# Staging slots, small reciprocals carried through DRAM, loads in pieces, and a mask moved to VectorE in an attention and feed-forward layer

## The chip, the cores and the metric

One core of one Trainium2 chip. The metric is the device time of one execution in microseconds (us), the median of three runs. TensorE does matmuls, VectorE (DVE in the rows) elementwise work and reductions, ScalarE (ACT) activations and copies, GpSimd (POOL) masks and some subtractions. SyncE (SP) issues nearly all DMAs, in program order: an instruction of its queue that waits holds up all that stand behind it.

## The reference

One layer over x of shape 4 x 256 x 512 in float32: attention with 32 heads of 16 and 8 key heads, causal, then a residual and a layer norm; a gated feed-forward part with integer rounding; a residual and a layer norm.

```python
q = (x @ Wq + bq)...; k = (x @ Wk + bk)...; v = (x @ Wv + bv)...
scores = jnp.einsum('bhqd,bhkd->bhqk', q, k) * scale
scores = scores + mask                     # -inf above the diagonal
attn = jax.nn.softmax(scores, axis=-1)
x = _layernorm(x + (einsum('bhqk,bhkd->bhqd', attn, v)... @ Wo + bo))
gate, up = x / 128 @ w_gate.T, x / 128 @ w_up.T
inter_q = trunc(clip(silu(gate) * up * 128, -128, 127))
x = _layernorm(x + trunc(clip(inter_q @ w_down.T * 128, -128, 127)))
```

## The kernel before, in words

float32 precision comes from splitting each operand into a rounded high part and the rest, a low part, and multiplying high by high, high by low and low by high: three matmuls for one. So each "chunk" (128 columns of a projection for a half, that is 512 tokens) is 12 matmuls of 512 columns (L482 stands for nearly all matmuls, since one helper issues them).

The work goes in halves (two sequences each). For a half there are six chunks: one of keys (K), one of values (V), four of queries. `SEQ` is their order; the first five are made up front, the others at fixed steps (`CHUNK_AT`). A chunk of keys or queries goes to a staging slot: ScalarE writes its high part (`high`, tile chunk_hi), VectorE its low part (`low`, chunk_lo), and SP's DMAs spread both over the partitions of KT or QT, where high and low parts stand in neighbouring rows, so that one matmul does all products (`stack_k`: 12 DMAs, `stack_q`: 3). There are two slots, so a third chunk waits until the DMAs of the first have landed (`slot_free`).

Then come 32 steps s, one for each key head and sequence; 16 belong to a half. The engines run one loop over i, and at i:

- TensorE: S0(i), the scores of the first 128 queries (four heads, first 128 keys) in bank 0; S1(i), those of the second 128 queries in banks 1 and 2; ST(i-6), the transposed scores with the maxima taken off; PV(i-8), probabilities times values, and sums of the probabilities by a column of ones; then a chunk if one is due at i.
- VectorE: M0(i), one maximum over bank 0 for all four heads (L927); a `low` part, if a chunk was made; M1(i), two maxima over banks 1 and 2 (L935).
- Every four steps (a unit) the maxima are transposed (L563), split into high and low rows (L942, L944) and sent to QT by SP, and ST of the unit needs them there (`max_in`).
- ScalarE: exponentials of ST, and a copy of PV's result to o_cols; GpSimd: the causal mask on the probabilities.
- Every unit, SP fetches outputs and sums to o_raw and o_sum (`outputs`; a sum is there 16 times, once for each element of a head), VectorE takes the reciprocal of o_sum, multiplies (L951, L953, `normalise_o`, at i = 14, 18, 22, 26, 30, 34, 38 and at the end), ScalarE and GpSimd split the product.

S0 of step s+1 waits for M0 of step s, since bank 0 is single; S1 likewise for M1. In S0 the mask is a matmul of later_keys by the identity, added in bank 0 ahead of the scores.

At i = 23 SP loads the output weights (1 MB) in one piece, then b_o and the tokens x (2 MB) in one, and at i = 26 the first two slices of the feed-forward weights (768 KB each). From i = 32 on the output projection runs (`project`), then a layer norm, and from there the feed-forward part, whose code is the same in both kernels.

Of the kernel before, what the change touches and what calls it, by code (L numbers as in the profile page):

```python
# [25 lines left out]
def layer(nc, xT, x_tok, w_qkv, b_qkv, w_o, b_o, w_gate_up, w_down, out):  # L26
# [48 lines left out]

    ctx = ExitStack()
    with ctx:
# [103 lines left out]
        x2_in, b_cols_in, bo_in, wo_in, x1_in = sem("x2_in"), sem("b_cols_in"), sem("bo_in"), sem("wo_in"), sem("x1_in")  # L181
# [10 lines left out]
        q_in = [sem("q_in0"), sem("q_in1")]  # L192
# [5 lines left out]
        o_in = [[sem(f"o_in{par}{gi}") for gi in range(2)] for par in range(2)]  # L198
        sum_inv, o_norm, o_hi_done, o_lo_done = sem("sum_inv"), sem("o_norm"), sem("o_is_hi"), sem("o_is_lo")
# [23 lines left out]

        def slot_free(engine, n):

            if n >= 2:
                half, m = STACKED[n - 2]
                if m == K:
                    engine.wait_ge(k_in[0], 96 * (half + 1))
                    engine.wait_ge(k_in[1], 96 * (half + 1))  # L230
                else:
                    dc = QCHUNK.index(m)
                    engine.wait_ge(q_in[dc % 2], q_landed(half, dc))

        def q_landed(half, dc):

            return 48 * (dc // 2 + 1) if half == 0 else 96 + 64 * (dc // 2 + 1)
# [881 lines left out]
```

## Time and profile before

| | us |
|---|---|
| median of three runs | 370.35 (368.98 to 370.83) |
| the profiled execution | 370.55 |
| its span (first to last instruction) | 368.6 |
| TensorE busy in the span | 328.7 (89%) |
| VectorE busy | 219.7 (60%) |
| ScalarE, GpSimd busy | 149.2, 129.7 |

Busy is the time in which an engine had an instruction running; matmuls overlap in a pipeline, so that busy time is no measure of how full TensorE is. A row of a timeline is: start, length, engine, line, operation, output <- inputs, shapes, count, and in brackets the idle time ahead of it with what ended it. SPq is an instruction in SP's queue: its length is the issue alone, not the transfer.

### The profile page before, as it was taken

The numbers are of one execution on the slowest core, as the hardware profiler recorded it, in microseconds if no ns is written. First come the engines' busy times: TensorE is split into PE (matmuls) and PEld (weight loads), VectorE is DVE, ScalarE is ACT, GpSimd is POOL, SyncE is SP. The second block draws the span as 40 slices with busy tenths as digits, with TensorE's granted clock in tenths as the row PEclk, the third lists the DMA queues.
The fourth block names the chain that finished last, engine by engine and source line by source line (L and its number), as shares of the span: only waits on it lengthen the run. The fifth ranks groups of instructions, "written<-read, shape, count | busy, mean of one in ns | idle before, by whom it ended". The sixth has DMA issues, their size and how long they took to land.

```text
span 368.6 us, 5291 instructions
## 1 busy us (share of the span) xinstructions
PE 328.7 (89%) x1896; PEld 248.6 (67%) x1896; DVE 219.7 (60%) x382; ACT 149.2 (40%) x280; POOL 129.7 (35%) x96
## 2 busy tenths in 40 slices
PE   7875799997979777799898899999999999999992
PEld 3553476665647444567577778888888888888882
DVE  5706758458595937937668683453354354357666
ACT  6701235554544635574612363332343342133332
POOL 9800673223242636593406307223444322000000
PEclk9995999998999988999999999999999999999997
DMA  6774214312223991100100402222210200001112
GB/s 182 245 230 177 85 34 155 119 65 86 79 73 134 304 292 38 48 34 29 59 28 2 171 0 87 85 85 85 85 52 34 85 1 0 1 2 57 45 42 85
DMA packets 18781, 32.27 MB, mean 88 GB/s; under 512 B 3016, under 2 KB 5576, under 8 KB 18760
## 3 DMA queue, kind: packets, MB, share of 16 engines
q1 hardware_dynamic: 18184, 30.94, 24.9%
q10 hardware_dynamic: 576, 1.05, 0.9%
q8 instruction: 13, 0.21, 0.2%
q14 instruction: 8, 0.07, 0.1%
HBM read 15.73 MB, written 2.10 MB: 48 GB/s over the span
## 4 chain that ended last, share of the span: by engine, by line
PE 62%; DVE 14%; SPq 8%; DMA 6%; POOL 4%; ACT 3%; issue 3%; DVEq 0%; ACTq 0%; POOLq 0%
PE bank L482 61%; DVE o_sum L951 6%; DMA o_sum<-o_cols 4%; SPq L298 4%; POOL KT L454 2%; DVE neg_max L927 2%; DVE neg_max L935 2%; POOL xT_lo L412 1%; DVE o_raw L953 1%; DMA KT<-chunk_lo 1%; DMA wqkv_raw<-w_qkv 1%; SPq L273 1%; DVE x1T_lo L973 1%; DMA QT<-max_rows 1%; PE bank L563 1%
## 5 line engine op out<-in xcount | busy, mean ns | idle before, releaser
L482 PE MATMUL bank<-x1T_hi,gate_up_hi 128*128 128x512 f32 x176 | 68.6, 390 | 2.0 <-DVE x1T_lo L973 2.0
L482 PE MATMUL bank<-x1T_lo,gate_up_hi 128*128 128x512 f32 x176 | 68.5, 389 | 0.0
L482 PE MATMUL bank<-x1T_hi,gate_up_lo 128*128 128x512 f32 x176 | 68.5, 389 | 0.0
L761 ACT ACTIVATE probs<-bank 128x512 f32<-128x512 f32 x96 | 50.4, 599 | 26.1 <-PE bank L482 26.0
L418 POOL TENSOR_SCALAR_AFFINE_SELECT probs<-probs 128x1024 f32<-128x1024 f32 x32 | 35.1, 1095 | 50.6 <-ACT probs L761 50.5
L440 POOL TENSOR_TENSOR gate_up_lo<-gate_up_raw,gate_up_hi 128x1024 fp32r<-128x1024 f32 x11 | 27.3, 2479 | 65.9 <-ACT gate_up_hi L782 65.9
L1025 DVE TENSOR_TENSOR val<-silu_g,bank 128x512 f32<-128x512 f32 x22 | 15.1, 687 | 54.6 <-PE bank L482 53.6
L482 PE MATMUL bank<-later_keys,identity_bf 128*128 128x256 bf16 (+1 forms) x96 | 31.6, 329 | 17.0 <-DVE neg_max L927 16.6
L482 PE MATMUL bank<-KT,QT 128*128 128x512 f32 (+1 forms) x128 | 41.5, 426 | 1.7 <-DVE neg_max L935 1.7
L935 DVE TENSOR_REDUCE neg_max<-bank 128x2 f32<-128x512 f32 x64 | 40.9, 679 | 0.0
L482 PEld LDWEIGHTS bank<-x1T_hi,gate_up_hi 128*128 128x128 f32 x176 | 33.0, 188 | 9.1 <-issue 2.2
L927 DVE TENSOR_REDUCE neg_max<-bank 128x4 f32<-128x512 f32 x32 | 22.0, 688 | 28.3 <-PE bank L482 28.2
L482 PEld LDWEIGHTS bank<-x1T_hi,gate_up_lo 128*128 128x128 f32 x176 | 33.0, 188 | 6.9
L482 PEld LDWEIGHTS bank<-x1T_lo,gate_up_hi 128*128 128x128 f32 x176 | 33.0, 188 | 6.7
L835 ACT ACTIVATE sign<-val 128x512 bf16<-128x512 f32 x22 | 13.9, 632 | 57.3 <-DVE val L1025 57.3
L482 PE MATMUL bank<-w_down_hi,inter_q 128*128 128x512 f32 (+1 forms) x99 | 35.3, 365 | 0.0
L482 PE MATMUL bank<-w_down_lo,inter_q 128*128 128x512 f32 (+1 forms) x99 | 35.2, 365 | 0.0
L482 PE MATMUL bank<-QT,KT 128*128 128x256 f32 (+1 forms) x128 | 32.3, 375 | 2.6 <-DMA QT<-max_rows 2.6
L482 PEld LDWEIGHTS bank<-later_keys,identity_bf 128*128 128x128 bf16 x96 | 9.4, 98 | 34.4 <-issue 24.4
L951 DVE RECIPROCAL o_sum<-o_sum 128x512 f32<-128x512 f32 x8 | 26.8, 3345 | 6.9 <-DMA o_sum<-o_cols 6.9
L482 PE MATMUL bank<-probs,v_ones 128*32 128x128 f32 (+1 forms) x512 | 28.7, 344 | 1.4 <-ACT o_cols L770 1.4
L482 PEld LDWEIGHTS bank<-QT,KT 128*128 128x128 f32 x128 | 23.6, 203 | 7.6 <-DMA QT<-max_rows 3.0
(99 smaller groups left out, 526.1 us busy)
## 6 DMA issues: line engine op xcount, KB each, us to landing
gate_up_raw<-w_gate_up SPq DMA_DIRECT2D x11, 512.0 KB, 3.4
QT<-chunk_hi SPq DMA_DIRECT2D x16, 256.0 KB
w_down_raw<-w_down SPq DMA_DIRECT2D x11, 256.0 KB, 3.6
KT<-chunk_hi SPq DMA_DIRECT2D x16, 128.0 KB, 2.6
QT<-chunk_lo SPq DMA_DIRECT2D x8, 256.0 KB
o_raw<-o_cols SPq DMA_DIRECT2D x16, 128.0 KB, 2.8
o_sum<-o_cols SPq DMA_DIRECT2D x16, 128.0 KB, 2.9
x<-x_tok SPq DMA_DIRECT2D x1, 2048.0 KB, 15.0
```

What stands on the lines that cost most here:

```text
L273: sp.dma_start(b_cols[:, m:m + 1], col, allow_slow_non_contiguous=True).then_inc(b_cols_in, 16)
L298: sp.dma_start(KT[half][W4 * a + r:W4 * a + W4:4, a, 4 * gh:4 * gh + 4, :].bitcast(F32), src.bitcast(F32)).then_inc(k_in[gh], 16)
L418: nc.gpsimd.affine_select(out=diagonal, in_=diagonal, compare_op=ALU.is_ge, fill=0.0, base=0, pattern=[[0, 2 * REP], [1, P]], channel_mult ...
L440: nc.gpsimd.tensor_tensor(gul[:, slot], gu_raw[:, slot], guh[:, slot].bitcast(F32), ALU.subtract).then_inc(gu_lo, 1)
L454: nc.gpsimd.memset(KT[1][:, :, :, :].bitcast(F32), 0.0).then_inc(kt_zero, 1)
L482: return nc.tensor.matmul(out, lhsT, rhs, start=start, stop=stop, skip_group_check=shared)
L761: nc.scalar.activation(dst, src, ACT.Exp, scale=SCALE).then_inc(exp_done, 1)
L835: nc.scalar.activation(sign[:, k % 2, :], val[:, k % 2, :], ACT.Sign).then_inc(sign_done, 1)
L927: nc.vector.tensor_reduce(dst, bank[0][:, :].rearrange("p (c a k) -> p c a k", c=2, a=2), AX.X, ALU.max, negate=True).then_inc(max0, 1)
L935: nc.vector.tensor_reduce(dst, bank[1 + c][:, :].rearrange("p (a k) -> p a k", a=2), AX.X, ALU.max, negate=True).then_inc(max1, 1)
L951: nc.vector.reciprocal(o_sum[:, par, :], o_sum[:, par, :]).then_inc(sum_inv, 1)
L1025: nc.vector.tensor_tensor(val[:, k % 2, :], silu_g[:, k % 2, :], ffn_bank[2 * k + 1][:, :], ALU.mult).then_inc(val_done, 1)
```

## The change

1. Chunks. The order of queries becomes 3, 0, 1, 2, so that the first query chunk, K and V are neighbouring columns: the first weight load takes 384 columns for each quarter of the contraction instead of 256, the second the other 384 in one DMA instead of two. K, the first query chunk and V are projected together. The first four staged chunks have slots of their own (first_hi, first_lo, in a region not used until later), and two rotating slots follow. Four of the 12 DMAs of the first keys go out from ScalarE's queue, and the first unit needs only the second half of the key heads. The keys of the second half are staged in four pieces, at i = 6 to 9.
2. The mask of S0. The matmul is gone. M0 is now, for each of four heads, a fused add of later_keys, negation and minimum (`tensor_tensor_reduce`), with an accumulator as its result.
3. Reciprocals. For the first five chunks of outputs (`BOUNCED`) SP fetches each sum once (128 x 32 instead of 128 x 512), VectorE inverts those, SP writes them to DRAM, waits for that, and reads them back with each repeated 16 times. The reciprocal comes one step earlier (i = 13, 17, 21, 25, 29), the product two steps later (16, 20, 24, 28, 32). The last three keep the old way, the reciprocal at i = 33, 37 and at the end.
4. Loads. Output weights in four pieces (i = 23, 24), b_o at 22, x in four pieces (i = 25, 26, 29, 30), feed-forward weights at 27 and 28; what uses them comes one step later.

```diff
         def slot_free(engine, n):
-            if n >= 2:
+            if n >= 6:
                 half, m = STACKED[n - 2]
...
-                mm(bank[0][:, :], identity_bf[:, :], later_keys[:, :, :].rearrange("p h k -> p (h k)"), True, False, True)
                 for c in range(2):
...
-                nc.vector.tensor_reduce(dst, bank[0][:, :].rearrange("p (c a k) -> p c a k", c=2, a=2),
-                                        AX.X, ALU.max, negate=True).then_inc(max0, 1)
+                for c in range(2):
+                    for a in range(2):
+                        h, place = 2 * c + a, 8 * a + 4 * gi + 2 * c + b
+                        if s:
+                            dve.wait_ge(max0, REP * s - REP + h + 1)
+                        nc.vector.tensor_tensor_reduce(out=masked_scores[:, h, :], in0=bank[0][:, h * P:(h + 1) * P],
+                                                       in1=later_keys[:, h, :], scale=-1.0, scalar=-MASKED, op0=ALU.add,
+                                                       op1=ALU.min, accum_out=neg_max[:, u, 0, place:place + 1]).then_inc(max0, 1)
...
+            def spread_inverse(ch):
+                sp.wait_ge(sum_inv, ch + 1)
+                sp.dma_start(inverse_sums[ch], sums[:, ch % 2, :]).then_inc(inverse_out, 16)
+                sp.wait_ge(inverse_out, 16 * (ch + 1))
+                sp.dma_start(o_sum[:, ch % 2, :], inverse_sums[ch].unsqueeze(1).to_broadcast([H // 4, HD, HALF])).then_inc(inverse_in, 16)
...
-            def normalise_o(ch):
+            def invert_sums(ch):
                 par = ch % 2
                 for gi in range(2):
                     dve.wait_ge(o_in[par][gi], 32 * (ch // 2 + 1))
-                nc.vector.reciprocal(o_sum[:, par, :], o_sum[:, par, :]).then_inc(sum_inv, 1)
-                dve.wait_ge(sum_inv, ch + 1)
+                s = sums if ch < BOUNCED else o_sum
+                nc.vector.reciprocal(s[:, par, :], s[:, par, :]).then_inc(sum_inv, 1)
+
+            def normalise_o(ch):
+                par = ch % 2
+                if ch < BOUNCED:
+                    dve.wait_ge(inverse_in, 16 * (ch + 1))
...
-            for e in range(UPFRONT):
+            high(0)
+            high(1)
+            act.wait_ge(kt_zero, 1)
+            stack_keys(act, 0, 1, (0, 2))
+            for e in range(2, UPFRONT):
                 high(e)
```

VectorE's queue from M1(13) to M1(15), before: the large reciprocal and its product stand between M1(14) and M0(15).

```order
L935 TENSOR_REDUCE neg_max<-bank 128x2 [waits s1_done] x2
L927 TENSOR_REDUCE neg_max<-bank 128x2x2 [waits s0_done]
L911 SCALAR_TENSOR_TENSOR chunk_lo<-bank,b_cols,chunk_hi 128x512 [waits chunk_is_hi]
L935 TENSOR_REDUCE neg_max<-bank 128x2 [waits s1_done] x2
L951 RECIPROCAL o_sum<-o_sum 128x512 [waits o_in01,o_in00]
L953 TENSOR_TENSOR o_raw<-o_raw,o_sum 128x512 [waits sum_inv]
L927 TENSOR_REDUCE neg_max<-bank 128x2x2 [waits s0_done]
```

The same stretch now. Each M0 is eight instructions, a fused one and an accumulator read for each of four heads (one pair is shown where the next three read alike).

```order
L992 TENSOR_REDUCE neg_max<-bank 128x2 [waits s1_done] x2
L1009 RECIPROCAL sums<-sums 128x32 [waits o_in01,o_in00]
L983 ISA masked_scores,neg_max<-bank,later_keys 128x128 [waits max0,s0_done]
L983 ISA neg_max 128x1
...
L962 SCALAR_TENSOR_TENSOR chunk_lo<-bank,b_cols,chunk_hi 128x512 [waits chunk_is_hi]
```

The small reciprocal now stands ahead of M0(14), and the product has left this stretch; it stands two steps on, behind M1(16).

SP's queue at i = 14, before: the staging of a query chunk, then outputs and sums of a group.

```order
L313 DMA QT<-zeros_53 4x8x256 [waits st_done]
L319 DMA QT<-chunk_hi 32x4x512 [waits chunk_is_hi]
L319 DMA QT<-chunk_hi 32x4x512
L319 DMA QT<-chunk_lo 32x4x512 [waits chunk_is_lo]
L338 DMA o_raw<-o_cols 64x512 [waits o_out]
L339 DMA o_sum<-o_cols 64x512
L328 DMA QT<-max_rows 2x8x256 [waits max_lo,max_hi]
```

And now:

```order
L336 DMA QT<-zeros_53 4x8x256 [waits st_done]
L343 DMA QT<-chunk_hi 32x4x512 [waits chunk_is_hi] x2
L343 DMA QT<-chunk_lo 32x4x512 [waits chunk_is_lo]
L362 DMA o_raw<-o_cols 64x512 [waits o_out]
L365 DMA sums<-o_cols 64x1x32
L372 DMA inverse_sums<-sums 128x32 [waits sum_inv]
L374 DMA o_sum<-inverse_sums 128x1x512 [waits inverse_out]
L352 DMA QT<-max_rows 2x8x256 [waits max_lo,max_hi]
```

Two DMAs have come in between the sums and the next unit's maxima, and the second waits for the first to land.

ScalarE's queue up front, before: the fourth activation waits for the landing of keys.

```order
L744 ACTIVATE chunk_hi<-bank,b_cols 128x512 [waits acc_done,b_cols_in]
L744 ACTIVATE chunk_hi<-bank,b_cols 128x512 [waits acc_done]
L740 ACTIVATE vT<-bank,b_cols 128x512 [waits acc_done]
L744 ACTIVATE chunk_hi<-bank,b_cols 128x512 [waits k_in1,k_in0,acc_done]
L744 ACTIVATE chunk_hi<-bank,b_cols 128x512 [waits q_in0,acc_done]
```

And now:

```order
L793 ACTIVATE first_hi<-bank,b_cols 128x512 [waits acc_done,b_cols_in]
L793 ACTIVATE first_hi<-bank,b_cols 128x512 [waits acc_done]
L281 DMA KT<-first_hi 16x4x512 [waits chunk_is_hi,kt_zero]
L281 DMA KT<-first_hi 16x4x512
L789 ACTIVATE vT<-bank,b_cols 128x512 [waits acc_done]
L793 ACTIVATE first_hi<-bank,b_cols 128x512 [waits acc_done] x2
```

Four DMA issues stand ahead of the values (two of them are shown), and the two activations behind wait for their matmuls alone.

## Rows read from the trace of the kernel before

**Rows 1.** Busy time by stretch: from:to, length, busy time of each engine, clock, DMA.

```profile
0.00:31.30 31.30, 21.34 (x81) 13.34 (x81) 14.33 (x26) 13.76 (x26) 16.63 (x17) 0.93 0.65 203
31.30:64.20 32.90, 29.94 (x162) 20.62 (x163) 23.20 (x40) 10.96 (x21) 16.30 (x9) 0.91 0.34 117
64.20:80.10 15.90, 15.90 (x128) 11.14 (x129) 8.04 (x14) 8.05 (x17) 4.38 (x4) 1.00 0.25 90
80.10:98.20 18.10, 15.74 (x124) 10.74 (x124) 12.80 (x17) 8.67 (x18) 5.66 (x5) 0.91 0.22 77
98.20:115.10 16.90, 14.54 (x123) 9.83 (x122) 12.78 (x17) 8.56 (x18) 5.66 (x5) 1.00 0.23 82
115.10:157.60 42.50, 32.26 (x276) 20.65 (x276) 32.66 (x41) 22.50 (x46) 22.25 (x20) 0.92 0.54 169
157.60:212.90 55.30, 49.77 (x331) 37.99 (x331) 36.01 (x50) 23.67 (x48) 25.14 (x20) 1.00 0.15 54
212.90:368.60 155.70, 149.20 (x678) 124.25 (x678) 79.92 (x179) 53.08 (x88) 33.70 (x18) 0.99 0.14 49
```

**Rows 2.** Timeline of the start: first high parts, first key DMAs, fourth chunk's high part.

```profile
15.43 1.26 ACT L744 ACTIVATE chunk_hi<-bank,b_cols 128x512 fp32r<-128x512 f32 x2
16.15 2.51 SPq L298 DMA_DIRECT2D KT<-chunk_hi  x4
28.67 1.27 ACT L744 ACTIVATE chunk_hi<-bank,b_cols 128x512 fp32r<-128x512 f32 x2 [10.23 <-DMA KT<-chunk_lo]
```

**Rows 3.** Timeline of VectorE, a low part, M1(14), to M0(15).

```profile
81.36 0.74 DVE L911 SCALAR_TENSOR_TENSOR chunk_lo<-bank,b_cols,chunk_hi 128x512 fp32r<-128x512 f32 x1
82.02 1.28 DVE L935 TENSOR_REDUCE neg_max<-bank 128x2 f32<-128x512 f32 x2
83.22 3.34 DVE L951 RECIPROCAL o_sum<-o_sum 128x512 f32<-128x512 f32 x1
...
87.20 0.68 DVE L927 TENSOR_REDUCE neg_max<-bank 128x4 f32<-128x512 f32 x1
```

**Rows 4.** Timeline of TensorE: the mask matmuls beginning S0(13) to S0(16), and ST(8).

```profile
74.47 0.39 PE L482 MATMUL bank<-later_keys,identity_bf 128*128 128x512 bf16 x1
...
80.09 0.39 PE L482 MATMUL bank<-later_keys,identity_bf 128*128 128x512 bf16 x1
...
81.18 0.94 PE L482 MATMUL bank<-QT,KT 128*128 128x512 f32 x4
...
82.84 0.39 PE L482 MATMUL bank<-later_keys,identity_bf 128*128 128x512 bf16 x1
...
88.03 0.42 PE L482 MATMUL bank<-later_keys,identity_bf 128*128 128x512 bf16 x1 [2.36 <-DVE neg_max L927]
```

**Rows 5.** Timeline of VectorE: a split of maxima, a short aggregate, and what follows each.

```profile
73.09 0.41 DVE L942 CAST max_rows<-bank 16x256 fp32r<-16x256 f32 x1 [0.17 <-PE bank L563]
73.53 0.41 DVE L944 TENSOR_TENSOR max_rows<-bank,max_rows 16x256 fp32r<-16x256 f32 x1
73.88 1.27 DVE L935 TENSOR_REDUCE neg_max<-bank 128x2 f32<-128x512 f32 x2
...
168.95 0.18 DVE L964 BATCH_NORM_AGGREGATE mean_var<-stats 128x2 f32<-128x6 f32 x1
169.05 3.33 DVE L951 RECIPROCAL o_sum<-o_sum 128x512 f32<-128x512 f32 x1
```

**Rows 6.** DMA issues: size of each, median us from issue to landing.

```profile
w_down_raw<-w_down SPq DMA_DIRECT2D x11, 256.0 KB, 3.6
...
out<-y SPq DMA_DIRECT2D x8, 256.0 KB, 2.0
```

**Rows 7.** The tile o_sum: landing times of its 16 DMAs.

```profile
DMA to landing us min/median/max: 2.8/2.9/8.6
```

**Rows 8.** Timeline behind the loads: ST(20) on TensorE, the fourth reciprocal on VectorE.

```profile
132.85 1.65 PE L482 MATMUL bank<-QT,KT 128*128 128x512 f32 x4 [2.33 <-DMA QT<-max_rows]
...
136.58 3.35 DVE L951 RECIPROCAL o_sum<-o_sum 128x512 f32<-128x512 f32 x1 [4.84 <-DMA o_sum<-o_cols]
```

More of the change, by code:

```diff
@@ L114, in layer @@
         b_cols = keep("b_cols", [P, 6], F32)
+        sums = keep("sums", [P, 2, 32], F32)
+        inverse_sums = nc.dram_tensor("inverse_sums", [BOUNCED, H // 4, HALF], F32, kind="Internal").ap()
         eps_col = keep("eps_col", [P, 1], F32)
@@ L191, in layer @@
         k_in = [sem("k_in0"), sem("k_in1")]
-        q_in = [sem("q_in0"), sem("q_in1")]
+        q_in = [sem(f"q_in{m}") for m in range(4)]
         s0_done, s1_done, max0, max1 = sem("s0_done"), sem("s1_done"), sem("max0"), sem("max1")
@@ L231, in slot_free, with q_landed, stack_keys @@
                 else:
[L232 to L237, printed above, removed]
+                    engine.wait_ge(q_in[m], q_landed(half))
+        def q_landed(half):
+            return 48 if half == 0 else 48 + 64
+        W4 = 4 * HD
+        def stack_keys(engine, n, gh, rs):
+            half = STACKED[n][0]
+            rows = slice(W4 * gh, W4 * gh + W4)
+            for r in rs:
+                if r == 1:
+                    engine.wait_ge(chunk_lo, n + 1)
+                else:
+                    engine.wait_ge(chunk_hi, n + 1)
+                src = (low_part(n) if r == 1 else high_part(n))[rows]
+                for a in range(2):
+                    engine.dma_start(KT[half][W4 * a + r:W4 * a + W4:4, a, 4 * gh:4 * gh + 4, :].bitcast(F32),
+                                     src.bitcast(F32)).then_inc(k_in[gh], 16)
         def down_part(n):
@@ L541, in scores0 @@
                 if s:
[L542 to L543 removed]
+                    pe.wait_ge(max0, REP * s)
                 for c in range(2):
[L545 removed]
+                    last = mm(bank[0][:, c * T:(c + 1) * T], QT[:, pairs_of(s) + c, keys], KT[half][:, :, g, keys], c == 0, c == 1, True)
                 last.then_inc(s0_done, 1)
@@ L624, in _ @@
             for c in range(C):
-                pe.wait_ge(w_hi, 2 * (c + 1))
-                pe.wait_ge(w_lo, 2 * (c + 1))
+                pe.wait_ge(w_hi, 3 * (c + 1))
+                pe.wait_ge(w_lo, 3 * (c + 1))
                 pe.wait_ge(x_hi, c + 1)
                 pe.wait_ge(x_lo, c + 1)
-                products(0, c)
-                products(1, c)
-            chunk(2)
+                for e in range(3):
+                    products(e, c)
             chunk(3)
@@ L974, in low_x1 @@
                                         x1h[half][:, :, tok].bitcast(F32), ALU.subtract).then_inc(x1_lo, 1)
-            for e in (0, 1, 3):
-                low(e)
+            low(0)
+            low(1)
+            low(3)
             dve.wait_ge(consts, 5)
```

215 lines of the change are left out of this document (117 added, 98 removed).

## The prediction

> **What bounds the kernel now.** I read the table of stretches first, cut where the work changes hands [rows 1]; its lengths add up to the span, 368.6 us. A (0 to 31.3) ends when VectorE starts M0(0); B (to 64.2) when ST(4) starts; C ends with S0(14), D with S0(18), E with S0(22), F with the last transpose of maxima at i = 32; G holds projection and layer norm; H is the feed-forward part. In H TensorE is busy for 149.2 of 155.7 us, at clock 0.99: nothing in the change reaches it. The time that can be won lies where TensorE stands still, so the reader should look at its busy time beside each length: A 21.3 of 31.3, D 15.7 of 18.1, E 14.5 of 16.9, F 32.3 of 42.5.
>
> Then the timelines, for what each stop waits for. In A the fourth high part waits 10.23 us for the landing of keys, since only two slots exist [rows 2], and behind it stand the low parts and M0(0). In D, E and F the large reciprocal holds VectorE: from 83.22 to 87.20 it does nothing else, M0(15) comes after it, and S0(16) starts at 88.03 after 2.36 us of idle TensorE [rows 3, 4]. In F there is also a collision with the loads: ST(20) waits 2.33 us for its maxima and VectorE 4.84 us for sums, whose landing takes up to 8.6 us where the median is 2.9 [rows 7, 8]. The granted clock is a mean of 0.91 to 0.93 in A, B, D and F, so part of these runs at the lower of its two levels (1.2 for 2.4 GHz), and 1.00 in E, which has a reciprocal too; I count nothing for it.
>
> **Prices.** A step without a chunk takes TensorE 2.75 us (S0(14) at 80.09 to S0(15) at 82.84), with one 5.62 (74.47 to 80.09), so a chunk is 2.87 [rows 4]. ST and PV are 1.66 of a step (81.18 to 82.84). M1 takes VectorE 1.20 (82.02 to 83.22), so one maximum over a bank, and the old M0, 0.60; reciprocal with product 3.98, the product 0.6 of it; a low part 0.66 [rows 3]; a split of maxima 0.79 (73.09 to 73.88) [rows 5].
>
> The mask matmul streams 512 columns. A chunk's matmul of 512 columns is 2.87 / 12 = 0.24 us, so I take 0.22 off each step: 2.53.
>
> The new M0 is four pairs, which no row shows. A PSUM operation of 256 elements starts its successor 0.35 us later [rows 5], one of 512 after 0.60 [rows 3]; on that line 128 elements are 0.22. For the accumulator read I take 0.10, the distance at which an instruction follows the two-element aggregate [rows 5]. A pair is 0.32 and M0 1.28. From below the read is free: 0.22, and M0 is 0.9. From above each instruction pays its full duration: 0.28 (0.41 for 256 elements, less 128 at 1.0 ns, the slope of that line) and 0.18: 0.46, and M0 is 1.84. I keep 1.28, since the rows show instructions overlapping their predecessor's end.
>
> The Trainium skill speaks against this: "VectorE: DVE Perf Modes", section "The DRAIN you can't avoid", says that the next operation doesn't start until the pipeline is empty, and that count of operations is what to save. The rows above disagree in part: the successor of a 0.41 us operation starts 0.35 after it, and the one of 0.18 after 0.10 [rows 5]. By the rule M0 is the upper bound; that is the second rival.
>
> The small reciprocal has 32 elements where 512 took 3.34 [rows 3]: 0.2 by their share, and with the fixed part of the line above (0.10 at no elements) 0.3. The way through DRAM is off VectorE: issue 0.6 (four in 2.51 [rows 2]), landing in DRAM 2.0, issue 0.6, landing 3.6 [rows 6], together 6.8. From below two landings of 2.0, 5.2. From above, beside the loads, one landing of 8.6 [rows 7], 13. It has three steps, over 7.5 us, less the time in which SP is still staging a chunk (four issues); I count 1 us of waiting in a unit, which lies in a step whose chunk gives VectorE 2.87 us of slack.
>
> **Stretch by stretch.**
>
> A. The first two high parts end at 16.69 now [rows 2]; with half the second weight loads issued I take 15.6. Then four issues on ScalarE (2.5), the values' copy (0.6, as a high part), their transposes (0.6, an estimate of mine: a quarter of a chunk's matmuls), chunk 4 (2.87) and its high and low part (0.7 each): M0(0) starts at 23.6. What is late next is chunk 4, not a landing. A gains 7.7; if the loads don't come earlier, 6.6; if the issues overlap the chunk, 9.5.
>
> B. Now VectorE paces: M0 and M1 are 2.48 where they were 1.80, before ST and PV fill TensorE's step. The path is: seven VectorE steps (0, 2, 3, 4, 6, 7, 8; of step 6 only M0), 16.2; two low parts and two splits of maxima on it, 2 x 0.65 and 2 x 0.8; three chunks, 8.6; score matmuls between them, 2.0; ST(3), PV(1), transposes and scores before ST(4), 3.2; a dozen hand-offs of 0.12, 1.4. Sum 34.3, against 32.9. The keys of the second half, in pieces between the maxima, don't hold SP then; today 12 issues in a row stand ahead of the second unit's maxima.
>
> C. One chunk and four steps: three masks save 0.7, three longer M0 cost as much or a little more: 16.1 against 15.9.
>
> D and E. After the chunk VectorE starts M0(14) 0.55 after S0, does three steps (7.4), a low part (0.65) and a split (0.8), with 0.3 of waiting for TensorE: 9.75. Then the rest of S1(17) (0.5), ST and PV (1.66) and the chunk (2.87): 14.8 each, against 18.1 and 16.9. TensorE alone would need 4 x 2.53 + 2.87 + 0.14 = 13.1.
>
> F. Ten steps with no chunk, so VectorE is the bound: 10 x 2.48, two splits 1.6, a low part 0.65, two products 1.2, two small reciprocals 0.6, the start 0.55: 29.4. Scores not ready when VectorE is, and inverses on their way: 2.5. Loads are now spread over about 24 us, so I leave 1.5 of the old 7.2 (2.33 + 4.84) [rows 8]. 33.4 against 42.5.
>
> G and H. The last three reciprocals stay as they are, and the chain behind the last of them with it: 55.3 and 155.7.
>
> Sum: 23.6 + 34.3 + 16.1 + 14.8 + 14.8 + 33.4 + 55.3 + 155.7 = 348.0. Around the span lie 370.55 - 368.6 = 1.95, so 350 us. The profiled execution stands 0.2 above the median of the runs, which I neglect. The gain is about 20: 7.7 from slots, 14.5 in D to F, less 1.6 in B and C.
>
> **Rivals.**
>
> 1. Forecast, 344 to 356: 0.52.
>
> 2. Each VectorE instruction pays its duration, M0 is 1.84. VectorE paces some 20 steps, 20 x 0.56 = 11: 361. For it: eight instructions in place of one; against it: the overlaps in rows 5. 0.17.
>
> 3. Accumulator reads are hidden and TensorE is the bound. D and E 13.1 each and 0.5 of waiting, F 25.7 + 1, C 15.0, B 31: 23.6 + 31 + 15 + 27.2 + 26.7 + 55.3 + 155.7 = 334.5, or 336; halfway cases up to 343. 0.14.
>
> 4. The way through DRAM, or SP behind it, becomes the wait. SP stands in it for 2.0 to 3.4 us in each unit and maxima come behind it. If the landings stretch to 8.6 [rows 7] beside the loads, the products at i = 28 and 32 come some 5 us late each: 350 + 8 to 10, 359. Against it: the maxima of the next unit are not due until two steps later. 0.10.
>
> 5. Slower: the fused operation runs at the pace of a slow VectorE program, as the reciprocal does at 6.3 ns an element (3.34 less 0.10, by 512) where a maximum takes 1. A pair is then 128 x 6.3 + 0.10 + 0.10 = 1.0 us, M0 4.0, a step on VectorE 5.2 and 32 of them with 7 low parts and 8 splits 177: 23.6 + 177 + 211 + 2 = 414. It decides from a pair of about 0.6 us, where 20 x 1.1 us eats the gain. For it: the operation stands in no row. Against it: it is an add and a minimum, no division. 0.05.
>
> 6. The slots change little, because M0(0) then waits for another landing (q_in or the second weights), A stays near 29, and VectorE's longer M0 eats the rest of the gain: near 370. 0.02.
>
> The range reaches to 341 below, leaving out most of rival 3, and to 361 above, leaving out half of rival 2 and rival 5: about 0.2 outside. Half a per cent is about what a measurement of this kernel can tell from no change. Faster by more than that holds 1 to 4: 0.93; within it rival 6: 0.02; slower, rival 5: 0.05.
>
> **What would show it.** In the profile after: M0(0) near 24 us; ST(4) near 58; units of D and E of 14.8; a pair of L983 starting 1.28 us before M1 does; the small reciprocal near 0.3; no wait of TensorE for VectorE over 2 us before i = 25; VectorE busier than TensorE in F, and G and H as long as now. I would be wrong if the pair is far from 0.32, if the products at 16, 20, 24 wait for over 2 us, or if G gets longer because x or weights arrive later.

## The result, and the profile after

| | before | after |
|---|---|---|
| median of the runs | 370.59 us (368.98 to 373.76) | 351.17 us (350.08 to 352.30) |
| the profiled execution | 370.55 | 352.30 |
| its span | 368.6 | 350.5 |
| TensorE, VectorE busy | 328.7, 219.7 | 323.4, 212.5 |

The ratio is 0.947, with a 95% interval from 0.940 to 0.954. The forecast was 350.0. Measured again beside the last group of experiments, the same changed kernel took 349.96 us (348.20 to 351.54, ratio 0.945, 0.940 to 0.950), so a difference of 2 us between two kernels here is read from stretches of their profiles, not from medians. Three kernels among the experiments have one execution over 1.5% above their fastest, and without it their medians are 347.75 (mask on TensorE), 353.38 (whole loads) and 344.07 (fill, x later).

The table of stretches of the changed kernel, cut at the same events as [rows 1] (from:to, length, busy time of each engine, granted clock, DMA):

```profile
0.00:23.86 23.86, 19.39 (x77) 13.26 (x77) 14.68 (x26) 13.66 (x26) 16.51 (x17) 1.00 0.77 235
23.86:58.36 34.50, 31.27 (x157) 21.26 (x156) 24.41 (x109) 10.96 (x21) 16.04 (x9) 0.85 0.35 123
58.36:74.03 15.67, 15.67 (x127) 11.22 (x126) 10.13 (x45) 8.05 (x17) 4.59 (x5) 1.00 0.29 99
74.03:87.83 13.80, 13.80 (x119) 9.52 (x118) 10.88 (x45) 8.56 (x18) 5.67 (x5) 1.00 0.30 103
87.83:101.64 13.81, 13.81 (x119) 9.52 (x118) 10.79 (x45) 8.56 (x18) 5.67 (x5) 1.00 0.30 103
101.64:135.08 33.44, 29.48 (x266) 18.44 (x265) 24.71 (x109) 21.58 (x46) 21.63 (x18) 1.00 0.63 202
135.08:194.70 59.62, 50.74 (x330) 39.15 (x331) 36.94 (x51) 24.41 (x48) 26.37 (x20) 0.97 0.19 63
194.70:350.50 155.80, 149.29 (x678) 124.36 (x678) 79.98 (x179) 53.10 (x88) 33.85 (x18) 0.99 0.14 49
```

| | A | B | C | D | E | F | G | H | span |
|---|---|---|---|---|---|---|---|---|---|
| before | 31.3 | 32.9 | 15.9 | 18.1 | 16.9 | 42.5 | 55.3 | 155.7 | 368.6 |
| predicted | 23.6 | 34.3 | 16.1 | 14.8 | 14.8 | 33.4 | 55.3 | 155.7 | 348.0 |
| after | 23.9 | 34.5 | 15.7 | 13.8 | 13.8 | 33.4 | 59.6 | 155.8 | 350.5 |

D and E are shorter than forecast, and G is longer. A, B and F agree, but in B and F by accident, as will be seen: the price of M0 was wrong, and something that was not counted, or counted too low, made up for it. Four places show this.

```profile
23.86 0.29 DVE L983 CUSTOM_DVE_ANT_0 masked_scores<-bank,later_keys 128x128 bf16<-128x128 f32 x1
24.08 0.08 DVE L983 DVE_READ_ACCUMULATOR2_ANT neg_max<- 128x1 f32 x1
24.08 0.28 DVE L983 CUSTOM_DVE_ANT_0 masked_scores<-bank,later_keys 128x128 bf16<-128x128 f32 x1
...
24.50 0.28 DVE L983 CUSTOM_DVE_ANT_0 masked_scores<-bank,later_keys 128x128 bf16<-128x128 f32 x1
24.71 0.08 DVE L983 DVE_READ_ACCUMULATOR2_ANT neg_max<- 128x1 f32 x1
24.71 1.28 DVE L992 TENSOR_REDUCE neg_max<-bank 128x2 f32<-128x512 f32 x2
```

The read starts together with the next fused operation, and that one starts 0.21 us after its predecessor, although this is busy for 0.28. So M0 ends, for M1, after 0.85 us; [rows 3] has 0.60 for the old one.

Second, VectorE in F, where it now waits for DMAs (in brackets the idle time and what ended it), and TensorE's ST(20) and ST(24); [rows 8] has ST(20) and a reciprocal of before.

```profile
112.22 0.69 DVE L1017 TENSOR_TENSOR o_raw<-o_raw,o_sum 128x512 f32<-128x512 f32 x1 [1.72 <-DMA o_sum<-inverse_sums]
117.68 0.35 DVE L1009 RECIPROCAL sums<-sums 128x32 f32<-128x32 f32 x1 [2.72 <-DMA sums<-o_cols]
...
130.55 0.35 DVE L1009 RECIPROCAL sums<-sums 128x32 f32<-128x32 f32 x1 [2.25 <-DMA sums<-o_cols]
```

```profile
116.93 0.96 PE L532 MATMUL bank<-QT,KT 128*128 128x512 f32 x4 [1.29 <-DMA QT<-max_rows]
...
129.80 0.96 PE L532 MATMUL bank<-QT,KT 128*128 128x512 f32 x4 [0.82 <-DMA QT<-max_rows]
```

The reciprocal itself is short (0.35 us), but VectorE stands 6.7 us before it and before a product.

Third, the fifth way through DRAM, on SP's queue (SPq, issues alone), and the product that waits for it on VectorE:

```profile
128.00 0.43 SPq L380 DMA_DIRECT2D x<-x_tok  x1
...
130.93 0.33 SPq L372 DMA_DIRECT2D inverse_sums<-sums  x1
137.26 0.67 SPq L374 DMA_DIRECT2D o_sum<-inverse_sums  x1
137.97 0.45 SPq L380 DMA_DIRECT2D x<-x_tok  x1
138.53 1.18 SPq L352 DMA_DIRECT2D QT<-max_rows  x2
```

```profile
141.12 0.69 DVE L1017 TENSOR_TENSOR o_raw<-o_raw,o_sum 128x512 f32<-128x512 f32 x1 [4.76 <-DMA o_sum<-inverse_sums]
...
145.22 3.35 DVE L1009 RECIPROCAL o_sum<-o_sum 128x512 f32<-128x512 f32 x1 [1.86 <-DMA o_sum<-o_cols]
```

The write to DRAM has landed only 6.3 us after its issue (130.93 to 137.26), behind the third piece of x and a slice of weights. SP stands for that time, with the last maxima and the next outputs behind it, and VectorE gets to the residual of the first token tile only after the product. From there the whole of G is later: its last reciprocal starts 34.2 us into G (which begins at 135.08), where it started 31.4 us into it before (from 157.60). First after, then before:

```profile
169.30 3.35 DVE L1009 RECIPROCAL o_sum<-o_sum 128x512 f32<-128x512 f32 x1 [2.58 <-DMA o_sum<-o_cols]
```

```profile
189.04 3.35 DVE L951 RECIPROCAL o_sum<-o_sum 128x512 f32<-128x512 f32 x1 [1.56 <-DMA o_sum<-o_cols]
```

Those are about 2.8 us of the 4.3 by which G is longer. The rest is the clock: behind that reciprocal the last projection matmuls follow each other after 0.43 us, at a granted clock of 0.50 from 176 to 179 us, where the clock was 1.00 throughout G before [rows 1]. From that reciprocal to the last low parts of x1T, with which G ends, it takes 22.8 us, where it took 21.2: about 1.6 us.

```profile
176.53 0.63 PE L532 MATMUL bank<-wo_hi,oT_hi 128*128 128x512 f32 x1
176.96 0.63 PE L532 MATMUL bank<-wo_lo,oT_hi 128*128 128x512 f32 x1
```

Fourth, the clock in B: four matmuls of chunk 6 on TensorE's timeline.

```profile
41.42 0.63 PE L532 MATMUL bank<-xT_lo,wqkv_hi 128*128 128x512 f32 x1
41.85 0.63 PE L532 MATMUL bank<-xT_hi,wqkv_hi 128*128 128x512 f32 x1
...
43.48 0.40 PE L532 MATMUL bank<-xT_lo,wqkv_hi 128*128 128x512 f32 x1
43.71 0.39 PE L532 MATMUL bank<-xT_hi,wqkv_hi 128*128 128x512 f32 x1
```

Matmuls of one shape follow each other after 0.43 us and, later in the same chunk, after 0.23. The granted clock from 36 to 42 us is 0.50, the lower of the two levels (1.2 for 2.4 GHz); the rows stand with the experiment below. It is 0.50 from 26 to 29 us as well, in chunk 5. In the 6 us ahead of the second stretch TensorE was busy for 4.6, and within it, up to 39.07, it stands for 1.12 us and waits for M1.

### The profile page after: what moved, and what is told of

The parts are those of the page before. It is cut to its first block, busy times and chain, and to the rows that moved or that the text cites. A ratio compares the mean times of both kernels' runs of the same rounds, so it can differ in the third digit from the quotient of the medians.

```text
span 350.5 us, 5486 instructions
## 1 busy us (share of the span) xinstructions
PE 323.4 (92%) x1864; PEld 246.7 (70%) x1864; DVE 212.5 (61%) x606; ACT 148.9 (42%) x280; POOL 130.3 (37%) x96
## 4 chain that ended last, share of the span: by engine, by line
PE 69%; DVE 9%; DMA 9%; SPq 5%; issue 3%; ACT 3%; ACTq 1%; POOL 0%; DVEq 0%
PE bank L532 68%; DMA sums<-o_cols 3%; DMA inverse_sums<-sums 3%; DMA o_sum<-o_cols 2%; DVE o_sum L1009 2%; DMA wqkv_raw<-w_qkv 1%; DVE neg_max L992 1%; DVE masked_scores L983 1%; SPq L352 1%; SPq L313 1%; ACTq L281 1%; DVE x1T_lo L1037 1%; SPq L362 1%; SPq L302 0%; DVE stats L1136 0%
## 5 line engine op out<-in xcount | busy, mean ns | idle before, releaser
L532 PE MATMUL bank<-KT,QT 128*128 128x512 f32 (+1 forms) x128 | 40.1, 399 | 5.7 <-DVE neg_max L983 2.5
L983 DVE CUSTOM_DVE_ANT_0 masked_scores<-bank,later_keys 128x128 bf16<-128x128 f32 x128 | 29.2, 283 | 17.3 <-PE bank L532 14.5
L532 PEld LDWEIGHTS bank<-x1T_lo,gate_up_hi 128*128 128x128 f32 x176 | 33.1, 188 | 6.8
L532 PE MATMUL bank<-QT,KT 128*128 128x256 f32 (+1 forms) x128 | 29.9, 356 | 2.1 <-DMA QT<-max_rows 2.1
L532 PEld LDWEIGHTS bank<-KT,QT 128*128 128x128 f32 x128 | 21.3, 195 | 14.7 <-DVE neg_max L992 5.0
L532 PE MATMUL bank<-probs,v_ones 128*32 128x128 f32 (+1 forms) x512 | 27.4, 332 | 1.4 <-ACT o_cols L818 1.4
L532 PEld LDWEIGHTS bank<-QT,KT 128*128 128x128 f32 x128 | 22.1, 191 | 6.0 <-DMA QT<-max_rows 2.5
L532 PE MATMUL bank<-xT_hi,wqkv_hi 128*128 128x512 f32 x48 | 20.7, 432 | 1.5 <-DVE xT_lo L949 1.2
L532 PEld LDWEIGHTS bank<-probs,v_ones 128*32 128x32 f32 x512 | 13.5, 109 | 11.2 <-POOL probs L468 1.9
```

Source lines behind the costliest of these rows:

```text
L532: return nc.tensor.matmul(out, lhsT, rhs, start=start, stop=stop, skip_group_check=shared)
L983: nc.vector.tensor_tensor_reduce(out=masked_scores[:, h, :], in0=bank[0][:, h * P:(h + 1) * P], in1=later_keys[:, h, :], scale=-1.0, scala ...
```

## The experiments

All of them change the changed kernel, unless said otherwise. The stretches of their profiled executions, in us, with the granted clock of B and F in brackets:

| | A | B | C | D | E | F | G | H | median |
|---|---|---|---|---|---|---|---|---|---|
| changed | 23.9 | 34.5 (.85) | 15.7 | 13.8 | 13.8 | 33.4 (1.00) | 59.6 | 155.8 | 351.17 |
| changed again | 24.0 | 30.9 (1.00) | 15.7 | 13.8 | 13.8 | 33.5 (.95) | 59.9 | 155.8 | 349.96 |
| six pairs | 24.9 | 35.8 (.86) | 16.3 | 14.6 | 14.6 | 32.7 (1.00) | 58.1 | 157.6 | 356.21 |
| mask on TensorE | 25.3 | 31.4 (.95) | 15.9 | 14.1 | 14.1 | 33.8 (.95) | 59.3 | 155.8 | 348.38 |
| no bounce | 24.4 | 33.0 (.90) | 15.7 | 18.6 | 18.2 | 37.0 (1.00) | 57.5 | 157.4 | 364.07 |
| two slots | 29.1 | 32.9 (.90) | 15.7 | 13.8 | 13.8 | 32.7 (.95) | 57.1 | 157.4 | 355.58 |
| whole loads | 23.3 | 34.3 (.85) | 15.7 | 13.8 | 13.8 | 39.6 (.87) | 54.2 | 157.4 | 353.47 |
| x later | 23.9 | 34.3 (.85) | 15.7 | 13.8 | 13.8 | 33.0 (.95) | 54.2 | 157.4 | 347.48 |
| fill B | 24.2 | 31.2 (1.00) | 15.7 | 13.8 | 13.8 | 33.1 (.95) | 58.5 | 155.8 | 347.61 |
| fill, x later | 24.0 | 31.2 (1.00) | 15.7 | 13.8 | 13.8 | 33.6 (.90) | 53.7 | 155.7 | 345.03 |
| the same, mask on TensorE | 26.3 | 31.4 (1.00) | 15.9 | 14.1 | 14.1 | 32.2 (1.00) | 53.7 | 155.7 | 345.62 |
| fill, x later, later inverse | 23.4 | 31.2 (1.00) | 15.7 | 13.8 | 13.8 | 37.2 (.86) | 58.0 | 157.4 | 352.05 |
| the same, mask on TensorE | 23.9 | 31.4 (1.00) | 15.9 | 14.1 | 14.1 | 35.4 (.95) | 56.9 | 155.8 | 350.78 |

H, whose code is the same in all, lies within 0.2 us of 155.8 or of 157.4; in the kernel with later x the difference lies in its first 11.4 us, at a granted clock of 0.85 (1.00 in the changed kernel).

**What a pair costs, and who paces.** M0 with two of its four pairs done twice, so that it lasts as long as the prediction said.

```diff
+    PAIRS = 6
-                for c in range(2):
-                    for a in range(2):
-                        h, place = 2 * c + a, 8 * a + 4 * gi + 2 * c + b
+                for n in range(PAIRS):
+                    h = n % REP
```

> The changed kernel with two of the four pairs of M0 done twice, so that M0 costs 1.27 us: the price that the prediction gave to four pairs. Theory A (the sums of the prediction hold, only the pair was mis-sized, and a shorter M0 was eaten by what it did not count): D and E 14.8 each in place of 13.8, F longer by 2 to 4, B by 2 to 3, in all 356 to 360 us. Rival (TensorE's own work and other waits hide most of M0's length): D and E 14.2 or less, in all 352 to 354.

```profile
77.11:91.75 14.64, 14.48 (x119) 9.65 (x118) 12.80 (x61) 8.57 (x18) 5.66 (x5) 1.00 0.28 98
91.75:106.39 14.64, 14.50 (x119) 9.65 (x118) 12.62 (x61) 8.57 (x18) 5.66 (x5) 1.00 0.29 97
106.39:139.10 32.71, 30.31 (x266) 18.60 (x265) 29.66 (x149) 22.07 (x48) 20.95 (x19) 1.00 0.63 206
```

356.21 us (ratio 0.960, 0.954 to 0.965), 5 to 6 slower. D and E come out at 14.64, and the prediction's sum for this M0 was 14.8: its arithmetic for the units holds, and only the pair's price was off. F doesn't get longer (32.7), though VectorE has 5.0 us more to do in it: it had 8.7 us of idle time there, 6.7 of them before DMAs. So F is not paced by VectorE's instructions, against both the prediction and the expectation of theory A. That the total lies in theory A's range is in part chance: of the 4.3 us by which the span is longer than the changed kernel's, 2.9 are in A and in H (the clock at its start), which the pairs don't touch, and F and G are shorter.

**The mask back on TensorE.**

```diff
+                mm(bank[0][:, :], identity_bf[:, :], later_keys[:, :, :].rearrange("p h k -> p (h k)"), True, False, True)
...
-                        nc.vector.tensor_tensor_reduce(out=masked_scores[:, h, :], in0=bank[0][:, h * P:(h + 1) * P],
...
+                nc.vector.tensor_reduce(dst, bank[0][:, :].rearrange("p (c a k) -> p c a k", c=2, a=2),
+                                        AX.X, ALU.max, negate=True).then_inc(max0, 1)
```

> The changed kernel with its mask part alone undone: the matmul of later_keys is back in S0 and M0 is one maximum over bank 0. Theory A (a pair of fused operation and accumulator read costs VectorE 0.21 us, M0 0.85, and TensorE paces the units): each step gets the 0.22 us of the matmul back, the units of D and E go from 13.8 to 14.7 each, F grows by 1 to 2, in all 355 to 357 us. Theory B (as predicted, M0 costs 1.28 and VectorE paces): the undone mask gives VectorE 0.68 us a step, D and E end at TensorE's 14.0 or stay, F gets shorter by some 4, in all 344 to 347.

348.38 us (ratio 0.937, 0.931 to 0.942): neither. One unit of its profile:

```profile
72.60:86.71 14.11, 14.11 (x123) 9.69 (x123) 10.28 (x17) 8.56 (x18) 5.67 (x5) 1.00 0.28 101
```

D and E go from 13.8 to 14.1, not to 14.7. From S0 to S0 the four steps of D take 2.76, 2.76, 2.97 and 5.62 us, and 2.52, 2.81, 2.85 and 5.62 without the mask: only the first gives the 0.22 us of a matmul back, and the third 0.12. In the others VectorE's longer M0 must hold TensorE by as much; this is argued, as the idle times there, under 0.2 us, don't name it, but a still longer M0 (above) lengthened the unit at once. Theory A's sign is right for the units and its size too large by two thirds. Theory B's 14.0 for the units is close, but its reason is not: F, which it had 4 us shorter, is 0.4 longer. The time came out lower all the same, with B at 31.4, where the clock was at 0.95. (The profiled execution was one of the longest of this kernel, 351.71 us, with a span 0.7 below the changed kernel's; what made the others shorter, no profile shows.) Hence a third theory, that the clock in B decides more than the mask does; the next kernel tests it.

**Matmuls of zeros in B,** where TensorE waits for VectorE.

```diff
+            def fill(s, count):
+                if s == 1:
+                    pe.wait_ge(chunk_lo, 3)
+                for _ in range(count if 1 <= s <= 5 else 0):
+                    mm(bank[6][:, :], zeros[:, 0:P], zeros[:, :], True, True)
...
+                fill(s, 1)
                 if s:
                     pe.wait_ge(max0, REP * s)
...
+                fill(s, 3)
```

> The changed kernel with matmuls of zeros (one before each S0, three before each S1, of steps 1 to 5) into a free bank, where TensorE waits for VectorE. Theory A (in B TensorE runs chunks 5 and 6 at the lower clock after such waits, which costs about 3 us): granted clock of B near 1.0 in place of 0.85, chunks 5 and 6 near 4 us in place of 5.7, B shorter by 2 to 3, in all 348 to 349.5 us. Rival (the slow matmuls lie beside VectorE's work and cost nothing): clock up, B and the time as before, 351; or the filler itself holds S0 and S1 back, 352 to 353.

347.61 us (ratio 0.938, 0.932 to 0.943), 2.4 to 3.6 below the changed kernel. The same two stretches of 3 us in three executions, first the changed kernel,

```profile
36.00:39.00 3.00, 1.95 (x7) 1.14 (x6) 2.25 (x13) 0.00 (x0) 2.85 (x2) 0.51 0.00 0
39.00:42.00 3.00, 2.93 (x8) 2.02 (x9) 2.65 (x12) 0.00 (x0) 3.00 (x1) 0.50 0.04 11
```

then the changed kernel measured again, with the same program,

```profile
36.00:39.00 3.00, 1.95 (x9) 1.31 (x9) 2.98 (x12) 0.00 (x0) 3.00 (x1) 1.00 0.04 11
39.00:42.00 3.00, 3.00 (x17) 2.31 (x16) 1.33 (x9) 0.69 (x1) 3.00 (x1) 1.00 0.00 0
```

and with the matmuls of zeros:

```profile
36.00:39.00 3.00, 2.56 (x14) 1.35 (x12) 2.81 (x13) 0.00 (x0) 2.85 (x2) 1.00 0.02 7
39.00:42.00 3.00, 3.00 (x17) 2.40 (x15) 1.35 (x5) 0.33 (x1) 3.00 (x1) 1.00 0.01 4
```

One program was at the lower clock here in one execution and not in another, with B at 34.5 and at 30.9; the execution at 1.00 has a wait of 1.05 us for M1 in this place, where the other has 1.12. With the zeros B had a granted clock of 1.00 in each of five profiles and was 31.2 to 31.4 long; without them, and with the mask on VectorE, it was 0.85 to 0.90 in six of seven. Over whole executions the mean granted clock was 0.985 to 0.992 in the six of this kernel, and 0.970 to 0.986 in the ten of the changed kernel. Theory A holds, with a time just under its range: chunk 6 takes 2.8 us with the zeros and 4.0 without (the expectation had 4 and 5.7), and the clock costs B up to 3.6 us (the kernel without a bounce, below, has only the second of the two stretches at 0.50, and a B of 33.0). The Trainium skill, "TensorE: Matmul & The Clock Gate", section "HAM oscillation — how this bites in real kernels", describes a kernel that waits for a DMA behind each group of matmuls, so that every group starts at the lower clock. Chunk 6 agrees in that it starts at 0.50 behind the wait that ends at 39.07; it differs in that the clock had fallen ahead of this wait (0.52 from 36 to 37), and that the same program passed the same place at 1.00.

**The last pieces of x later.**

```diff
-                if i in (29, 30):
-                    load_x1(i - 27)
+                if i == 35:
+                    load_x1(2)
+                    load_x1(3)
```

> The changed kernel with the last two pieces of x loaded at i = 35 in place of 29 and 30; nothing needs them before the loop ends. Theory A (these loads stretched the fifth bounce's landing in DRAM to 6.3 us, and G got 4.3 us longer by it): the landing falls to 2 to 3 us, the product at i = 32 starts near 137 in place of 141.1, G 56 to 57, in all 347 to 349 us. Rival (the feed-forward weights ahead of them are what stretches it): landing over 5, 350 to 352. Second rival (the wait is in SP's order, not in the landing): the product at 139 to 140, in all 350.

347.48 us (ratio 0.937, 0.932 to 0.943). SP's queue, the product, and G:

```profile
131.29 0.58 SPq L372 DMA_DIRECT2D inverse_sums<-sums  x1
135.29 0.67 SPq L374 DMA_DIRECT2D o_sum<-inverse_sums  x1
```

```profile
139.40 0.69 DVE L1018 TENSOR_TENSOR o_raw<-o_raw,o_sum 128x512 f32<-128x512 f32 x1 [3.71 <-DMA o_sum<-inverse_sums]
...
141.55 3.33 DVE L1010 RECIPROCAL o_sum<-o_sum 128x512 f32<-128x512 f32 x1
```

```profile
134.41:188.57 54.16, 49.09 (x330) 37.99 (x331) 37.85 (x51) 24.31 (x48) 27.41 (x21) 1.00 0.22 79
```

G falls from 59.6 to 54.2, below what it was before the change. Of these 5.4 us, 3.9 are the chain up to the last reciprocal, which now starts 30.4 us into G instead of 34.2, and 1.6 the clock at G's end, which is 1.00 here. But H then starts at the lower clock and is 1.6 longer, so that G and H together gain 3.8. The mechanism is theory A's only in part: the landing takes 4.0 us, not 2 to 3, so the slice of weights that is still ahead of it probably has its share, and the product is 1.7 earlier, not 4; at 139.4 it is where the second rival had it. The larger part comes behind it: the sums of the next chunk are there when VectorE wants them (reciprocal at 141.55 in place of 145.22), most likely since the fourth piece of x is not beside them, which was not tested by itself.

**Both together.**

> The changed kernel with both the matmuls of zeros in B and the later pieces of x. Theory A (two separate losses, clock in B and collision in G): the gains of 3.6 and 3.7 us add up, 343 to 345 us, B near 31.2 and G near 54. Rival (a lower clock that is kept out of B comes later, in F or H, as the granted clock of 0.95 and 0.85 there in these two kernels hints): 345.5 to 347.

345.03 us, ratio 0.930 (0.925 to 0.935): the interval lies apart from that of the changed kernel, which neither edit's alone does. The stretches show that B and G keep their gains (31.2 and 53.7); F was at clock 0.90, which speaks for the rival, and the time lies between the two ranges. With the next one it is the fastest kernel of the study, 5 to 6 us under the changed one and 26 under the one before.

**The same with the mask on TensorE** (the two edits above in one kernel).

> As the run before, with the mask back on TensorE. It tells whether the mask part was worth anything once the clock in B is kept up by other matmuls. Theory A (the mask on TensorE costs 0.2 us a step where TensorE paces, less what S1 waits for VectorE anyway: 0.3 for each unit of D and E, measured; it helped only by keeping the clock of B up): slower than the run before by 1 to 2.5 us, 344.5 to 347. Rival (the mask on VectorE is a loss in its own right, by holding S0 and S1 for M0): faster than the run before by 1 or more, 341 to 343.

345.62 us (ratio 0.930, 0.925 to 0.934), no difference that can be measured, where both theories had one of 1 us or more. D and E lose 0.3 each, as in the other pair, and F gains 1.4 at a clock of 1.00 for 0.90. So with mask on TensorE and on VectorE the kernels stand at 348.38 to 349.96 or 351.17, 345.62 to 345.03, and (below) 350.78 to 352.05: this part of the change bought nothing that shows in the time. That the clock is why it was as good as free in F was not tested by itself.

**All large reciprocals back.**

```diff
-    BOUNCED = 5
+    BOUNCED = 0
...
-        return UNIT * ch + UNIT - 1 + LAGV + 2
+        return UNIT * ch + UNIT - 1 + LAGV + (3 if ch < 5 else 2)
...
```

> The changed kernel with all reciprocals of 128 x 512 and none through DRAM; reciprocal and product of the first five chunks of outputs at i = 14, 18, 22, 26, 30 as in the kernel before. Theory A (the reciprocals held the units of D to F, and their way through DRAM gives part of it back in F and G): D and E 16 to 17.5 each, F longer by 3 to 5, G shorter by about 1, in all 358 to 362 us. Theory B (nearly all of the 14.5 us that the prediction gave D to F is the reciprocals'): 363 to 366. Rival (the loads in pieces did most of it): under 355.

364.07 us (ratio 0.982, 0.977 to 0.986), 13 to 14 slower; D, E and F give 4.8, 4.4 and 3.6 of it. The timelines of VectorE and TensorE in D:

```profile
76.24 3.34 DVE L1009 RECIPROCAL o_sum<-o_sum 128x512 f32<-128x512 f32 x1
79.61 0.69 DVE L1017 TENSOR_TENSOR o_raw<-o_raw,o_sum 128x512 f32<-128x512 f32 x1
```

```profile
81.29 1.01 PE L532 MATMUL bank<-KT,QT 128*128 128x256 f32 x3 [2.81 <-DVE neg_max L983]
```

It is the picture of [rows 3, 4]: S0(16) waits for M0(15), and that for the reciprocal. Theory B holds: 12.8 of the 14.5 us that the prediction gave D to F, and of the 16.5 that D to F gained, are the reciprocals'.

**Two staging slots.**

```diff
-            return first_hi[:, n, :] if n < 4 else t_hi[:, n % 2, :]
+            return t_hi[:, n % 2, :]
...
-            if n >= 6:
+            if n >= 2:
```

> The changed kernel with the two rotating staging slots for all chunks; order of chunks, weight loads and staging as changed. Theory A (the slots end the wait of the third high part, and with it most of A's 7.4 us): the high parts of the third and fourth staged chunk wait for landings as before, A 29.5 to 31.5, in all 357 to 359 us. Rival (the three chunks projected together, the wider weight load and the issues on ScalarE's queue did it): A 25 to 27, in all 352 to 354.

355.58 us (ratio 0.957, 0.953 to 0.961), 4.4 to 5.6 slower; A is 29.1. The wait of [rows 2] is back on ScalarE:

```profile
26.43 1.27 ACT L793 ACTIVATE chunk_hi<-bank,b_cols 128x512 fp32r<-128x512 f32 x2 [7.93 <-DMA KT<-chunk_lo]
```

Nearer to theory A, but between the two: of the 7.4 us that A gained, the slots are 5.2 and the rest of the new start 2.2. (A is 23.3 to 24.9 in the kernels with the new start and M0 on VectorE, so both are good to about 1 us.)

**Loads in one piece.**

```diff
-                if i in (23, 24):
...
+                if i == 23:
+                    sp.wait_ge(acc_done, len(SEQ))
+                    sp.dma_start(wo_raw[:, :, :], w_o.rearrange("(c p) n -> p c n", p=P)).then_inc(wo_in[0], 16)
+                    sp.dma_start(x1[:, :, :], x_tok.rearrange("(t p) d -> p t d", p=P)).then_inc(x1_in[0], 16)
+                if i == 26:
+                    weights(0, 0)
+                    weights(1, 1)
...
```

> The changed kernel with output weights and x each loaded in one piece at i = 23 and both slices of feed-forward weights at i = 26, as in the kernel before. Theory A (the pieces are worth what the prediction gave them, 5.7 us, all in F): F longer by 4 to 6, G as now or 1 to 2 shorter, in all 353 to 357 us. Theory B (the pieces only moved the collision out of F into G): F longer by 3 to 4, G shorter by as much, since no x is on its way at the fifth bounce, in all 349.5 to 352.

353.47 us (ratio 0.948, 0.944 to 0.953; the interval overlaps that of the changed kernel). ST(20), and the stretches F and G:

```profile
122.72 1.65 PE L529 MATMUL bank<-QT,KT 128*128 128x512 f32 x4 [7.60 <-DMA QT<-max_rows]
```

```profile
100.87:140.45 39.58, 30.37 (x266) 19.32 (x264) 24.71 (x109) 21.80 (x46) 20.69 (x18) 0.87 0.54 184
140.45:194.63 54.18, 49.04 (x330) 37.99 (x331) 37.22 (x51) 24.43 (x48) 28.25 (x21) 1.00 0.17 60
```

F loses 6.2 and G wins 5.4: the pieces moved the collision from F to G (theory B's mechanism, with larger sizes: the fifth write lands after 2.5 us here). They were worth 0.8 in these two stretches and 2.4 with H, which starts at the lower clock here, so that the total is in theory A's range.

**Reciprocals and products of F one or two steps later,** on top of both edits.

```diff
-        return UNIT * ch + UNIT - 1 + LAGV + 2
+        return UNIT * ch + UNIT - 1 + LAGV + (3 if ch in (3, 4) else 2)
...
-        return inverse_at(ch) + (3 if ch < BOUNCED else 1)
+        return inverse_at(ch) + (4 if 2 <= ch < BOUNCED else 3 if ch < BOUNCED else 1)
...
```

> The kernel with later x and the matmuls of zeros, and besides the reciprocals of the fourth and fifth chunk of outputs one step later and the products of the third to fifth one or two steps later (25, 30, 34 in place of 24, 28, 32); the fifth is spread behind the last maxima. Theory A (in F VectorE stands before sums and inverses that are still on their way, 8 us in all, with TensorE's scores behind it): F 29 to 31.5 in place of 33.6, no wait of VectorE for sums over 1 us before i = 30, in all 340.5 to 343 us. Rival (the landings decide, and the wait comes back at the products or in G): 343.5 to 346.

352.05 us (ratio 0.949, 0.944 to 0.953): 7 us slower, a miss for theory A. TensorE now waits at ST(20), which it reaches earlier (at 110.16 in place of 113.44) and starts at the same time (113.82 without this edit),

```profile
113.55 1.65 PE L533 MATMUL bank<-QT,KT 128*128 128x512 f32 x4 [3.39 <-DMA QT<-max_rows]
```

and SP waits for buffers: its `outputs` of a chunk may only overwrite o_raw when the low part of the chunk two before is done, and that comes behind the later product. The waits of SP (total, times, longest), first with the edit, then without:

```profile
SPq L360 <- POOL oT_lo L475: 20.9, 3, 8.0
```

```profile
SPq L360 <- POOL oT_lo L475: 4.3, 3, 3.0
```

The rival is right that the waits come back, but the time lies far above its range, and what brings them is not the landings that it named: a later product holds SP, and all that SP has behind it.

> As the run before, with the mask back on TensorE. Theory A (with fewer waits in F the 0.2 us of the mask matmul counts in each of its steps too): slower than the run before by 2 to 3.5 us. Rival (it costs 0.3 us a unit in C to E and gives as much back in F, where it keeps the clock up): within 1 us of it.

350.78 us (ratio 0.949, 0.944 to 0.954), 1.3 below the run before: theory A's sign is wrong, and the rival's "within 1 us" is just missed.

**The changed kernel once more,** as the measure for this group.

> The changed kernel as it is, beside the others of this group on one chip, as the measure for them. 350 to 352 us, a ratio of 0.943 to 0.949 to the kernel before. If it comes out under 349, the gains read for the later x and for the matmuls of zeros (3.6 us each) are partly a difference between chips.

349.96 us. It lies 1.2 under the first median, so the gains of the two edits are 2.4 to 3.7 us each, not surely 3.6.

## Why the prediction was right, and where it was wrong

**The total** (350.0 for 351.17) was right, with terms that missed in both directions, so that its closeness is partly luck: measured less predicted is +0.3 in A, +0.2 in B, -0.4 in C, -1.0 in D and in E, 0.0 in F, +4.3 in G, +0.1 in H.

**A, the slots.** Right: M0(0) at 23.86 for 23.6. Late next was chunk 4, as said (its low part ends as M0(0) starts), but the landing of the last query rows is as late: S0(0) waits 0.95 us for it. The slots alone are worth 5.2, where the gain of 7.7 was put down to them.

**The pair.** This step failed: "For the accumulator read I take 0.10". The read costs nothing from start to start; a pair is 0.21, the bound from below, and M0 0.85 instead of 1.28. The Trainium skill has the rule that fits, in "VectorE: DVE Perf Modes", section "Two Vector instructions with no wait between them": an instruction is held until all earlier ones have finished when one of its inputs, or its output, starts in another quadrant of the partitions than the last one in the same memory did, or when the instruction in front of it carries a scalar operand from another quadrant than its other input; an accumulator output makes two instructions, each judged by itself. All of these start at the first partition and have constants for scalars, so that none is held, and 0.21 us from start to start of an operation that is busy for 0.28 agrees. I had weighed the trace against the section on the DRAIN alone (the advice to save on the count of operations stands in the section "Rules for kernel authors" of the same page of the Trainium skill). Rival 2, with M0 at 1.84, falls by the same rows, and rival 5 too.

**D and E.** "does three steps (7.4)" rests on that price; with 2.05 us for a step, VectorE no longer paces, and TensorE is busy for all of 13.8. That is the premise of rival 3, and its 13.1 was 0.7 short, most likely since VectorE still holds TensorE a little: a longer M0 made the unit longer at once. With M0 at 1.27 the units are 14.64 for the forecast 14.8.

**B.** The number is right by two errors. At a granted clock of 1.00 B is 30.9 us, not 34.3 (rival 3 said 31); the rest is the clock, of which the prediction said "I count nothing for it" and which it had before it in [rows 1]. It costs up to 3.6 us, in two stretches, and not in every execution.

**F.** "Ten steps with no chunk, so VectorE is the bound" failed, and "I leave 1.5" of the load collisions was too little. VectorE's share would have been shorter by ten times 0.43; the waits for sums and inverses are 6.7 us and those of ST 2.1. The two cancel, roughly. That reciprocals were the main thing to win was right: 13 to 14 us without them.

**G.** "stay as they are" failed. The fifth way through DRAM lies beside x, its landing took 6.3 us where 2.0 was taken, and G is 4.3 longer, about 2.8 by the chain behind it and 1.6 by the clock at its end, which was counted nowhere. Rival 4 had this mechanism and the product at i = 32 some 5 us late (4.76 us of idle time); at i = 28 it didn't happen. Moving two loads behind it gives 3.9 of the chain back. The prediction named the sign to look for: "if G gets longer because x or weights arrive later".

**Open.** Why one execution of a program has the lower clock at 26 to 29 and 36 to 42 us and another not, why it falls now at the end of G and now at the start of H, and whether F would be shorter with its clock held up, wasn't settled.

## What to carry to other kernels

Price a short operation with an accumulator by starts, not by its length and not with an extra instruction on top, and look for who paces at both ends of that price before summing. A load that is cut into pieces still has to go somewhere: look at what small, awaited transfers lie beside each piece, above all a write that SP itself waits for, and put pieces nobody needs behind them. Where a cut in one engine's work makes TensorE wait, read the granted clock of that stretch too: taking a matmul off it, or leaving it idle, may cost as much as it saves, and moving the mask bought nothing here that shows.

## What the runs showed of the hardware

- A fused add and minimum of 128 elements from PSUM starts its successor after 0.21 us, and reading its accumulator adds nothing to that.
- A 16 KB write to DRAM landed after 2.6 us in the median and after 6.3 at worst, beside larger loads.
- With twenty matmuls of zeros, spread over five steps, the granted clock of that stretch was 1.00 in all five profiles, where it was 0.85 to 0.90 in six of seven without them.
